# Redistribution of the row sends of a routed feed-forward layer: 18 instead of 36 in the stage ahead, the others in portions beside the passes of the last stage

**Profile.** How to read it: one execution, slowest core, us unless ns; L and a number is a source line. 1 busy time by engine, 2 the same in 40 slices (tenths; PEclk the granted TensorE clock), 3 DMA queues, 4 the chain that set the end, 5 groups by cost and what they waited for, 6 DMA issues and landing times.

```text
span 2343.4 us, 66168 instructions
## 1 busy us (share of the span) xinstructions
PE 2115.9 (90%) x27363; PEld 1748.6 (75%) x27363; DVE 1564.3 (67%) x3426; ACT 1268.5 (54%) x3517; POOL 983.1 (42%) x1119
## 2 busy tenths in 40 slices
PE   5899999999988999956999699999997699999997
PEld 4688888887875888845998366666665678888886
DVE  5876677667543666545774376665675578898886
ACT  4645554554324767622555376666755255566664
POOL 3444334333314443323787443420116768343333
PEclk9899999999999999967999699999988799999998
DMA  4001100111103000011442300000003367767674
GB/s 147 30 18 32 38 30 15 36 38 35 38 3 120 11 20 20 20 64 54 122 122 37 85 2 2 2 29 2 2 2 114 118 213 209 186 170 176 166 174 93
DMA packets 115724, 163.88 MB, mean 70 GB/s; under 512 B 31968, under 2 KB 92000, under 8 KB 114016
## 3 DMA queue, kind: packets, MB, share of 16 engines
q1 hardware_dynamic: 89024, 119.27, 16.1%
q0 software_dynamic: 26400, 40.39, 8.6%
HBM read 116.39 MB, written 43.23 MB: 68 GB/s over the span
## 4 chain that ended last, share of the span: by engine, by line
PE 67%; DVE 13%; issue 8%; POOL 6%; ACT 3%; DMA 3%; SPq 0%; POOLq 0%; DVEq 0%; ACTq 0%
PE bank L3110 11%; PE bank L1935 8%; PE bank L834 4%; PE bank L1522 4%; PE bank L924 3%; PE bank L934 3%; PE bank L938 3%; PE bank L1603 2%; POOL blocks L501 2%; PE bank L2342 2%; DVE f_Y L3273 2%; DVE a_acc L1037 2%; PE bank L1587 1%; PE bank L1570 1%; PE bank L2366 1%
## 5 line engine op out<-in xcount | busy, mean ns | idle before, releaser
L3353 POOL DMA_INDIRECT out<-f_Y,f_id x98 | 165.8, 1691 | 227.8 <-DVE f_Y L3273 151.0
L1037 DVE SCALAR_TENSOR_TENSOR a_acc<-a_praw,a_convw,a_acc 128x256 f32<-128x256 f32 x345 | 200.3, 587 | 9.5 <-ACT a_acc L1182 1.2
L3110 PE MATMUL bank<-f_exT,f_wp 128*128 128x512 f32 (+1 forms) x840 | 181.5, 364 | 3.9 <-DVE f_Hp L3254 2.4
L1120 DVE COPY_PREDICATED wa<-masks,bank 128x512 f32<-128x512 uint8 x128 | 93.6, 734 | 102.5 <-PE bank L938 102.3
L3110 PEld LDWEIGHTS bank<-f_exT,f_wp 128*128 128x128 f32 x840 | 139.9, 190 | 27.7 <-DVE f_Hp L3254 3.7
L501 POOL DMA_INDIRECT blocks<-wa,wd x128 | 131.9, 1030 | 39.7 <-issue 38.5
L834 PE MATMUL bank<-XT,wa 128*128 128x256 f32 x512 | 145.6, 413 | 0.0
L304 POOL TENSOR_SCALAR rs<-mv 128x2 f32<-128x2 f32 x42 | 10.6, 252 | 296.2 <-DVE mv L285 295.5
L1748 POOL TENSOR_TENSOR b_P<-b_P,b_rec 128x616 f32<-128x616 f32 x64 | 77.6, 1213 | 116.7 <-DVE b_rec L1657 116.7
L3273 DVE SCALAR_TENSOR_TENSOR f_Y<-bank,f_wsel,f_Y 128x256 f32<-128x256 f32 x294 | 122.7, 478 | 0.4 <-PE bank L3110 0.3
L1258 ACT ACTIVATE wa<-bank 128x256 f32<-128x256 f32 x160 | 59.4, 386 | 109.2 <-PE bank L924 108.2
(11 more groups left out here) (474 smaller groups left out, 6248.9 us busy)
## 6 DMA issues: line engine op xcount, KB each, us to landing
wa<-in_f_w SPq DMA_DIRECT2D x118, 384.0 KB, 3.8
wa<-in_c_w SPq DMA_DIRECT2D x64, 256.0 KB, 3.4
f_ex<-blocks SPq DMA_DIRECT2D x20, 584.0 KB, 5.2
wb<-grown SPq DMA_DIRECT2D x4, 1536.0 KB, 7.1
a_KQg<-grown SPq DMA_DIRECT2D x4, 1536.0 KB, 7.6
a_E<-decays SPq DMA_DIRECT2D x16, 256.0 KB, 4.0
f_ex<-blocks SPq DMA_DIRECT2D x9, 292.0 KB, 3.6
X<-in_x SPq DMA_DIRECT2D x4, 512.0 KB, 5.3
```

What stands on the lines that cost most here:

```text
L1037: i = v.e.scalar_tensor_tensor(A_, praw[:, c, :, j:j + BT_], convw[:, c, j:j + 1], A_, ALU.mult, ALU.add)
L1120: i = v.e.copy_predicated(xx[c % 2], masks[:, l].unsqueeze(2).broadcast_to([P, 2, H, R]), b.ap.rearrange("p (w h r) -> p w h r", w=2, h=H))
L3110: i = t.e.matmul(out_, lhsT[x], rhs[y], start=n == 0 and first, stop=n == 2 and last_, skip_group_check=True)
L3353: g.e.indirect_dma_start(out_rows, bass.IndirectOffsetOnAxis(ido[t % 4][:, m:m + 1], 0), Y[t % 2][:, m, :], None, bounds_check=B * T - 1, ...
```

**Old kernel.**

- median of 3 runs: 2347.03 us
- the profiled execution's own time, its span: 2345.2 us, 2343.4 us
- TensorE busy: 2115.9 us (90%)
- VectorE, ScalarE, GpSimd busy: 1564.3, 1268.5, 983.1 us
- mean granted clock of TensorE: 0.944
- sends (L501): 128, 131.9 us busy, mean 1030 ns
- scatters (L3353): 98, 165.8 us busy, mean 1691 ns

**Reference program.**

```python
scores = sigmoid(x @ gate_w.T)                       # 2048 tokens, 32 experts, 4 groups
# the best 2 groups by score + bias, then the best 8 experts in them
topk_w = 2.5 * topk_w / (topk_w.sum(-1) + 1e-20)
g = einsum('th,eih->eti', x, expert_gate)
u = einsum('th,eih->eti', x, expert_up)
outs = einsum('eti,ehi->eth', silu(g) * u, expert_down)
final = (gathered(outs, topk_idx) * topk_w).sum(1)   # for each token its 8 experts
x = x + final + shared_mlp(x)                        # x ahead of it is normed: LN(x)
```

**Change tried.** The 64 sends of tiles 0 to 7 are listed block by block. Before, 36 of them stood in stage E, four a step, and the other 28 at the head of stage F, ahead of pass 0. Sends of tiles 8 to 15 followed in pass 5 (blocks 0 to 3, 32 of them), and 8 after the last scatter of each of tiles 0 to 3 (blocks 4 to 7). Now 18 stand in stage E, two a step, and 20 in passes 0 to 4, four a pass. In pass 5 stand 16 (tiles 8 to 15 for blocks 0 and 1). The 74 that are left are ordered by block: three a pass in passes 6 to 13, four a pass in passes 14 to 25, and two in pass 26. Ahead of each portion of passes 1 to 4 and from 6 on GpSimd waits until VectorE has made `hidden` of the pass before. The scatters keep their places: scatter j of a 512-row tile t stands at the end of step 14 + 4t + j (pass 26 begins 12 passes after pass 14).

```diff
         sends = [("send", n, b) for b in range(NB4) for n in range(NTH)]
-        SENT_AHEAD = 4 * (2 * NT + 3 - 26)
+        EARLY, MORE = 4, 4
+        SENT_AHEAD = 2 * (2 * NT + 3 - 26)
...
                 if g > 25:
-                    order += sends[4 * (g - 26):4 * (g - 25)]
+                    order += sends[2 * (g - 26):2 * (g - 25)]
...
-            order = [("stat", "F", last)] + sends[SENT_AHEAD:] + [("norm", "F", last)]
+            order = [("stat", "F", last), ("norm", "F", last)]
+            early, left = sends[SENT_AHEAD:SENT_AHEAD + EARLY * 5], sends[SENT_AHEAD + EARLY * 5:]
+            left = [s for b in range(2, NB4) for s in left + late_sends if s[2] == b]
+            turns_to_send = {p: early[p * EARLY:(p + 1) * EARLY] for p in range(5)}
+            for p in range(6, NP):
+                n = 3 if p < 14 else MORE
+                turns_to_send[p], left = left[:n], left[n:]
             for p in range(NP + LAG + 6):
                 order += at_pass.get(p, [])
                 if p == 5:
-                    order += [s for s in late_sends if s[2] < 4]
+                    order += [s for s in late_sends if s[2] < 2]
+                if turns_to_send.get(p):
+                    order += [("pass", p - 1)] * (p > 0) + turns_to_send[p]
...
                     order += [("scatter", t, j)]
-                    if j == 3:
-                        order += [s for s in late_sends if s[2] == t + 4]
...
                     elif what == "send":
                         send(g, s)
+                    elif what == "pass":
+                        g.wait_ge(hidden.sem, hidden.at[s[1],])
```

**Forecast.** It took late normed and packed rows to bound stage F's head, and a nearly full TensorE, with GpSimd beside it, from pass 14. About 29 us lost less 12 won gave 17 us slower, 2364 us, 8 times in 10 between 2350 and 2378.

**Effect.** Slower: a run takes 0.66% more time than it did.

The changed kernel took 2361.11 us (median of 10 runs, 2352.62 to 2370.68) beside 2345.84 us for the kernel before (10 runs): ratio 1.0066, 95% interval 1.0049 to 1.0082, so about 15 us slower. The profiled execution took 2361.94 us, its span is 2360.1 us, the mean granted clock 0.94.

A forecast was written before the change was run, and what follows sets the result against it.

The forecast's parts named there:

- The gain: Head of stage F: TensorE's 9.3 us wait for the last normed tile and most of 4.0 us for packed rows go, 9 to 13 us.
- The loss: Passes 14 to 25: sends now among the scatters delay ScalarE's first write of tile 4, 25 to 34 us lost.
- GpSimd's line was to start at 1907 us: Pass 14: GpSimd may start its first portion only after pass 13's hidden, about 1907 us on the old time axis.
- The line itself: From pass 14 to tile 2's last scatter: 48 sends (66 us) and 12 scatters (22 us), 88 us, ending near 1995.
- The landing: Before tile 4's first write: a scatter landing adds about as much as TensorE takes up by running ahead, a few us.
- running ahead: Before tile 4's late first write: TensorE can take up a few us of the delay this way.
- Nothing of the loss is regained: After tile 4's late write: GpSimd has time to spare, TensorE bounds again, and 0 us comes back.
- The strongest way to the other side: Stage F: faster sends or mostly hidden backlog, scatters don't hold TensorE, only the gain left, 2336 us; faster by over 0.3%: 0.10.

**Why the prediction was right, and which of its steps missed.**

The forecast was 2364 us, 17 us slower (12 won, 29 lost); measured were 2361.11 us, 15 us slower. The mechanism was the one forecast. That the sum came within 2 us is in part luck: errors of 2 to 3 us in its terms, named below, offset each other.

**The main cause.** The last stage works its packed rows in tiles, a tile of 512 rows in four passes. From its pass 14 on, GpSimd has four sends (indirect DMAs that pack rows for the experts) and one scatter (an indirect DMA that adds finished rows of a tile to the output) to issue in each pass, 7.2 us (86.3 us for 12 passes), while TensorE needs some 4.4 us for a pass (17.7 us from one tile's first write to the next in the kernel before). The scatters stand behind the sends in GpSimd's order, so they come later with each tile, and ScalarE may not write a buffer Y, in which a tile's output rows are summed, again until the scatters of two tiles back have landed. It was held 11.3, 13.6 and 12.3 us at the first writes of tiles 2, 3 and 4, and TensorE stood 25.4 us behind it. With four buffers Y in place of two these waits were gone and the time was 2346 us, a ratio to the kernel before of 1.0013 (0.9989 to 1.0037) in place of 1.0066 (1.0049 to 1.0082), so some 12 us of the 15 went; the same buffers left the kernel before as it was (1.0001).

GpSimd's busy share over the whole kernel is 42%, beside TensorE's 90%, and doesn't show this. In the stretch from 1896 to 1983 us GpSimd is busy 68.3 of 87 us, and most of the rest are the 0.30 us between two of its instructions, so it has no time to spare; TensorE is busy 64.6. The Trainium skill, in "Perfetto Trace Analysis", section "Identifying the Most-Contended Engine", takes the occupancy percentage as the measure for GpSimd. The trace agrees when the share is taken over that stretch, where GpSimd's 79% is the highest (TensorE 74%), and does not when it is taken over the kernel; that GpSimd has no time left at 79% shows only once the gaps between issues are counted in.

**The gain, forecast 9 to 13 us: 13.9 measured, the reason right.** The reason given was that the last norm's small GpSimd steps stood behind a run of sends. After the change they come at once, TensorE transposes the last normed tile at 1810.40 us and not at 1819.85, and with the waits for packed rows ahead of tile 1 down from 4.0 to 1.1 us the first write of tile 1 comes 13.9 us sooner. Of the two things that the forecast named as the reason, fewer sends in the stage ahead and none ahead of the last norm at the head of the last stage, only the first counted: with 18 sends put back into the stage ahead, and still none ahead of that norm, the wait was back at 9.2 us.

**The loss, forecast 25 to 34 us: the first write of tile 4 came 32.3 us later against that of tile 1.** Three terms were off. GpSimd's line was to start at 1907 us on the time axis of the kernel before, once `hidden` of pass 13 (VectorE's product of gate and up) was made. That product ends at 1909.6 us in the trace of the kernel before, and the line started 0.8 us after it, at 1896.5 us in the changed kernel, which with the 13.9 us won is 1910.4: 3.4 us later than forecast. The line itself, 48 sends at 1.38 us and 12 scatters at 1.86 us, 88 us, took 86.3: on the mean a send 1.33 us (median 1.29) and a scatter 1.91 (median 1.86). The 1.38 had been read from eight sends of which single ones were busy up to 1.41 us, and the long ones were rarer after the change. The landing, taken to cancel with what TensorE can run ahead, came 2.3 us after the end of the last issue. Together that is 1999.0 us against 1966.7, the 32.3.

TensorE itself lost less than ScalarE's write. Its three waits were 25.4 us, and behind each of them it worked for a few microseconds at the granted clock 0.50, so that the up product next to it took 4.15, 4.71 and 4.09 us in place of 2.96. By an estimate from these rows and those of the down product (1.65 us for half of one in place of 0.84) the lower clock cost 2.0, 2.6 and 1.9 us. The forecast had no term for it. The first two lie inside the time that GpSimd's line set and only shortened the waits behind them; the third comes on top. Waits of 25.4 and slow products of 4.6 us, less a wait of 0.8 us for packed rows that only the kernel before has in this stretch, leave some 3 of the 32.3 us, which TensorE had made up by running ahead, as forecast: from tile 1's first write to the first wait it worked for 21.8 us, where tile 2's first write followed tile 1's after 17.75 us in the kernel before.

**"Nothing of the loss is regained": missed by 3 us.** Tile 5 was 16.9 and tile 6 15.6 us late, after 18.4 at tile 4. By the same estimate most of it is the 3 us that TensorE had run ahead: it was itself only some 15 us late when the last wait ended. From there the 1.9 us at the lower clock came on top, and the kernel before lost 1.1 us of its own to packed rows between tiles 4 and 6, where the changed kernel found them ready.

**The strongest way to the other side** was that the scatters would hold nothing up, with 2336 us. But they held it up, as the waits of 25.4 us show. The saving of 14 us shows as such at tile 1 and is paid for later: with the 18 sends put back into the stage ahead the kernel was no better and no worse (2360 us, 18 us slower than the kernel before beside it), with two held tiles in place of three.

**What the waits for passes did: nothing.** The change also lets GpSimd wait, ahead of each portion of sends, until `hidden` of the pass before is made. Without these waits the kernel took 2363 us. GpSimd waited 7.7 us at pass 4, and without them 7.3 us for the routing of the second half instead; from pass 5 on it is behind, and only at passes 13 and 14 did a wait hold it, for 0.3 and 0.4 us beyond the usual gap.

**Why spreading the same sends thinner did not cure it.** With three sends a pass instead of four from pass 14 on, the backlog per pass was smaller but lasted four tiles instead of three, and the kernel took 2351 us. The trace shows 4 us won where 11 were expected, and the measured ratio (1.0057) can't be told from that of four a pass. What the expectation of that run had missed was that a scatter took 7.8 us from issue to release there, against 3.8, and held GpSimd itself for 3.2 us. In both kernels GpSimd has the same 128 sends to issue, and the last one was issued at 1985.8 us before the change and at 1984.5 after it: the change won almost no time for the sends, and put them ahead of the scatters, which were needed first.

**What stays open.** The split of the 13.9 us gain beyond the 9.45 us of the last normed tile and 2.9 us of row waits was not measured by itself, why a scatter lands after 3.8 us in one run and after 7.8 in another is open, and no order of the sends that keeps the gain without the loss was tried.

**What to carry to other kernels.**

An engine that issues indirect DMAs is a queue with a price for each entry (here 1.33 us for a send and 1.91 us for a scatter on the mean) whatever its busy share over the kernel says: sum the entries per step and compare with the step of the engine that bounds. Ahead of moving work into such a queue, find which entries others wait for and how deep the buffer behind them is; a backlog grows by the difference in each step and comes due when the buffer's slack is used up. Freed time at the front is only kept if the last needed entry of the queue also comes sooner, and deeper buffers alone may just show the same backlog at its next customer (25.4 us at Y became 15.7 us at packed rows).

**What the runs showed of the hardware.**

An indirect send of 128 rows occupies GpSimd 0.97 us with 0.30 us to the next, so 1.28 us each at the head of the last stage, and 1.33 on the mean (median 1.29) among the scatters, which take 1.91 (median 1.86); a few sends were busy up to 1.7 us. The Trainium skill, in "DMA: Bandwidth & Descriptors", section "Anatomy of one DMA — SWDGE (gpsimd) path", puts most of the fixed 2 us of such a DMA on the write receipt and calls descriptor generation small. Here the landing wasn't what limited the line: it was GpSimd's 1.28 us an issue. Which part of that is descriptor generation no run here shows. The landing of the scatters, which add into DRAM, came 3.8 us after the issue's start in the changed kernel and 7.8 us after it with three sends a pass, where GpSimd itself then stood 3.2 us for it. The median of 16 scatters from 1900 to 1985 us of the kernel before was 6.8 us. What made the one slower was not settled.

TensorE's granted clock was 0.50 (1.2 GHz) after each of the three waits of 7.4 to 9.7 us and 1.00 again after it had worked for some microseconds; an up product of 12 matmuls took 4.1 to 4.7 us there in place of 2.96.
